# Turning the last 20 input tiles of an attention-and-FFN kernel by transposing DMAs instead of TensorE

## What was changed

Tiles 12 to 31 of `x` (block 3's on) are turned by a DMA transpose from `xn` into `xnT`, issued by SyncE at given slots (`TURNED_AT`); their slots on TensorE and the evictions to `xnT` on VectorE are gone. The four tiles of `x2` for the first FFN block, which were slots too (`tp2`), are turned by DMA transposes in steps 26, 27, 43 and 44. Where a step has two units, the first is now always evicted by VectorE and the second by ScalarE; in the steps that had a turn, ScalarE evicted both. The second group's layernorm (`LN_ONE`) goes over steps 18 to 27 of its group rather than 18 to 23. The loads of the down weights start at step 37 rather than 40, pause at the end of the lead and go on at the FFN's step 5 rather than 1. The sums of weights of the FFN's second block (`BUILD_AT`, `STORE_AT`) lie in other steps.

```diff
     for blk in (2, 3):
...
-        for u, unit in enumerate(keys + vals if blk == 2 else vals + keys):
-            if u % 4 == 2:
-                ahead.append(tp(4 * (blk + 1) + u // 4))
-            ahead.append(unit)
+        ahead += keys + vals if blk == 2 else vals + keys
...
-    turn_at = {(1, 3, 5, 6)[j] + first: 20 + 4 * b + j for b, first in enumerate((0, 24, 32)) for j in range(4)}
...
             step.append(units[u])
-            if u in turn_at:
-                step.append(tp(turn_at[u]))
-        if turned2 < 4 and K == (30, 32, 39, 40)[turned2]:
-            step.insert(1, ("tp2", turned2, None, None, None, None, None, None))
-            turned2 += 1
...
-        turns = any(what[0] in ("tp", "tp2") for what in step)
         for k, what in enumerate(step):
-            two = not turns and len(step) > 1
-            eng = "dve" if what[0] in ("tp", "tp2") or two and k == 0 else "act"
+            eng = "dve" if len(step) > 1 and k == 0 else "act"
...
+TURNED_AT = {NAHEAD - 16 * (2 - b) + 3 + 2 * j: 12 + 4 * b + j for b in range(2) for j in range(4)}
+TURNED_AT.update({NAHEAD + first + j: 20 + 4 * b + j for b, first in enumerate((0, 24, 32)) for j in range(4)})
...
-        _s, _n = TP_AT[_T] - 5, TP_AT[_T] - 2
+        _p = TP_AT[_T] if _T < 12 else [p for p, T in TURNED_AT.items() if T == _T][0]
+        _s, _n = _p - 5, _p - 2
...
-LN_ONE = {18: [("stat", 0, 0), ("stat", 0, 1)],
-          20: [("stat", 1, 0), ("var", None, 0), ("stat", 1, 1), ("var", None, 1)],
-          21: [("res", None, 0), ("res", None, 1), ("st3", None, 0)],
-          22: [("out", None, 0), ("st3", None, 1)], 23: [("out", None, 1)]}
+LN_ONE = {18: [("stat", 0, 0)], 19: [("stat", 0, 1)], 20: [("stat", 1, 0), ("var", None, 0)],
+          21: [("stat", 1, 1), ("var", None, 1)], 22: [("res", None, 0)], 23: [("res", None, 1)],
+          24: [("st3", None, 0)], 25: [("st3", None, 1)], 26: [("out", None, 0)], 27: [("out", None, 1)]}
...
+TURN_AHEAD = {26: 0, 27: 1, 43: 2, 44: 3}
...
+    def wait_turned(eng, T):
+
+        if T < 12:
+            wait_copied(eng, [TP_AT[T]])
+        else:
+            eng.wait_ge(q_xT[T % 4], 16 * (T // 4 - 2))
...
@@ normalize(T), ScalarE: the buffer of xn
-                if T >= 4:
+                if T >= 16:
+                    wait_turned(a, T - 4)
+                elif T >= 4:
                     a.wait_ge(pe_slot, TP_AT[T - 4] + 1)
...
@@ down weights, GpSimd's queue
-                if K >= LEAD - WD_EARLY:
+                if 0 <= K - 37 < WD_EARLY:
 
                     g.wait_ge(pe_slot, STEP_SLOTS[K][0])
-                    load_wd(K - LEAD + WD_EARLY)
+                    load_wd(K - 37)
...
-                if n == 0 and 1 <= u <= 16:
-                    if u == 1:
+                if n == 0 and 5 <= u <= 20:
+                    if u == 5:
                         g.wait_ge(pe_slot, NSLOT)
                     g.wait_ge(pe_gate, u + 1)
-                    load_wd(WD_EARLY + u - 1)
+                    load_wd(WD_EARLY + u - 5)
...
@@ SyncE's queue
+            def turn_x(T):
+
+                sp.wait_ge(act_xn, T + 1)
+                sp.wait_ge(pe_slot, LAST_UNIT[T // 4 - 2] + 1)
+                sp.dma_start_transpose(xnT_part(T), xn[T % 4][:, :]).then_inc(q_xT[T % 4], 16)
+
             def turn_x2(T):
 
-                sp.wait_ge(pe_up, NHT * (T // 4))
+                if T >= 4:
+                    sp.wait_ge(pe_up, NHT * (T // 4))
                 sp.wait_ge(dve_x2, T + 1)
                 sp.dma_start_transpose(x2T_part(T), x2[T % 2][:, :]).then_inc(q_x2T[T % 2], 16)
...
-            for blk in (2, 3):
-                store_qk(blk, 0)
-                store_qk(blk, 1)
+            for p in range(NAHEAD - 32, NAHEAD):
+                if p in TURNED_AT:
+                    turn_x(TURNED_AT[p])
+                if SLOTS[p].kind == "qk" and SLOTS[p].i == 3:
+                    store_qk(SLOTS[p].blk, SLOTS[p].which)
```

More of the change, by code:

```diff
@@ L163, in slot_order @@
         units += [val(blk, j, c) for blk in pair for j in range(4) for c in range(2)]
-    turn_at = {(1, 3, 5, 6)[j] + first: 20 + 4 * b + j for b, first in enumerate((0, 24, 32)) for j in range(4)}
     steps, at = [], 0
-    turned2 = 0
     for K in range(LEAD):
@@ L218 @@
 TP_AT = {s.T: p for p, s in enumerate(SLOTS) if s.kind == "tp"}
-TP2_AT = {s.T: p for p, s in enumerate(SLOTS) if s.kind == "tp2"}
 FIRST_V = {s.blk: p for p, s in reversed(list(enumerate(SLOTS))) if s.kind == "v"}
-LAST_UNIT = {s.blk: p for p, s in enumerate(SLOTS) if s.kind not in ("tp", "tp2")}
+LAST_UNIT = {s.blk: p for p, s in enumerate(SLOTS) if s.kind != "tp"}
 DIRECT = (8, 27)
@@ L269 @@
           25: [("st3", None, 0)], 26: [("st3", None, 1)], 27: [("out", None, 0)], 28: [("out", None, 1)]}
-SCALE, SCALE_ONE = {21: (0,), 22: (1,)}, {20: (0, 1)}
+SCALE = {21: (0,), 22: (1,)}
+TURN_AHEAD = {26: 0, 27: 1, 43: 2, 44: 3}
 TURN_AT = {24: (0, 1), 28: (2,), 29: (3,)}
@@ L304, in ln_scales @@
     G, off = group_of(K)
-    return [] if G is None else [(G, d) for d in (SCALE_ONE if G == 1 else SCALE).get(off, ())]
+    return [] if G is None else [(G, d) for d in SCALE.get(off, ())]
 def av_of(K):
@@ L364, in build @@
     q_bs = {name: [sem(f"q_bs_{name}{g}") for g in range(3)] for name in STORED}
+    q_xT = [sem(f"q_xT{i}") for i in range(4)]
     q_x2T = [sem(f"q_x2T{i}") for i in range(2)]
@@ L492, in copied_to @@
             return xnT_part(s.T), turned[s.bank][:, :]
-        if s.kind == "tp2":
-            return x2T_part(s.T), turned[s.bank][:, :]
         if s.kind == "v":
@@ L555, in slot_ready @@
                     t.wait_ge(act_xn, s.T + 1)
-                elif s.kind == "tp2":
-                    t.wait_ge(dve_x2, s.T + 1)
                 elif s.kind == "qkn":
@@ L560, in slot_ready @@
                 elif s.kind == "qk":
-                    wait_copied(t, [TP_AT[4 * s.blk + j] for j in range(4)])
+                    for j in range(4):
+                        wait_turned(t, 4 * s.blk + j)
                 else:
-                    wait_copied(t, [TP_AT[4 * s.blk + s.j]])
+                    wait_turned(t, 4 * s.blk + s.j)
                     t.wait_ge(q_w[4 + s.c], 16)
@@ L586, in slot @@
                 slot_ready(p)
-                if s.kind == "tp2":
-                    return turn(turned[s.bank], x2[s.T % 2]).then_inc(pe_slot, 1)
                 if s.kind == "tp":
@@ L668, in gate @@
                 if ht == 0:
+                    for d in range(2):
+                        t.wait_ge(q_x2T[d], 32 * (n + 1))
                     if n == 0:
                         wait_copied(t, range(NAHEAD, NSLOT))
-                    else:
[L672 to L677, removed]
+                    elif n == 1:
+                        t.wait_ge(act_cp, 4)
+                    else:
+                        t.wait_ge(dve_add, adds(n - 1, 6, 0))
                 elif n < NBLK - 1:
@@ L993, in layernorm2 @@
                     v.wait_ge(pool_B, 4 * G + 2 + d + 1)
[L994 to L997, removed]
+                    if n >= 2:
+                        v.wait_ge(q_x2T[d], 16 * (n // 2))
                     v.tensor_scalar(x2[d][:, :], xt[:, :], mvB[:, 2 * (4 + s):2 * (4 + s) + 1],
@@ L1421, in _ @@
                         store_v(3, 1)
+                if K in TURN_AHEAD:
+                    turn_x2(TURN_AHEAD[K])
                 for K_, c in av_of(K):
@@ L1426, in _ @@
                     if i == 0:
-                        sp.wait_ge(act_xn, 32)
-                        sp.wait_ge(pe_slot, TP_AT[31] + 1)
+                        for T in range(28, 32):
+                            wait_turned(sp, T)
                     load_wgu(i)
```

## What the kernel has to compute

```python
# x: (16, 2048, 1024) f32; LN has no scale or shift
x = x + LN(attn(LN(x), Mq, Mk, Mv))
x = x + LN(ffn(LN(x), w_gate, w_up, w_down))

# attn: 8 heads, K = 64, V = 128
scores = einsum('bhqk,bhck->bhqc', q, k)
att = softmax(scores / 8, axis=1)     # over the QUERIES, of scores seen as (B*H, C, C)
att4 = att.reshape(B, C, H, C)        # a plain reshape: heads and queries mix
out = einsum('bqhc,bhcd->bqhd', att4, v)
# ffn: int32 weights times 1/127, hidden 3072
h = silu(x @ wg.T) * (x @ wu.T);  ffn = h @ wd.T
```

## The kernel as it stood

| | before |
|---|---|
| median of 3 runs | 1658.72 us (1655.46 to 1935.91) |
| the profiled execution's own time | 1656.89 us |
| its span (slowest core, 7) | 1655.3 us |
| spans of the cores | 1643.5 to 1655.3 us |
| TensorE busy | 1606.1 us, 97% |
| VectorE / ScalarE busy | 1083.8 us, 65% / 809.4 us, 49% |
| moved by DMA | 313.83 MB, mean 190 GB/s |

### Profiler output for the unedited kernel

The page is one execution under the profiler, slowest core; times in us unless marked ns, Lnnn a source line. Parts: engine busy times, 40 slices in busy tenths (PEclk is TensorE's granted clock), DMA queues, the critical chain, the costliest instruction groups (busy, mean ns, idle before and its releaser), DMA issues.

```text
span 1655.3 us, 34841 instructions; the slowest of 8 cores (1643.5 to 1655.3 us)
## 1 busy us (share of the span) xinstructions
PE 1606.1 (97%) x10981; PEld 820.6 (50%) x10981; DVE 1083.8 (65%) x2272; ACT 809.4 (49%) x985; POOL 138.4 (8%) x284
## 2 busy tenths in 40 slices
PE   7999989889999999999999999999999999999997
PEld 4544544444554555555555555555455545544443
DVE  5444475646574788677767776777677767776455
ACT  3335676645543555465546553655465645531221
POOL 2111021111100000000000000000000000000001
PEclk8999999999999999999999999999999999999998
DMA  9899978699967767875677577856865777546534
GB/s 193 179 210 182 192 169 148 141 211 229 242 180 186 209 193 234 210 224 156 199 210 210 154 199 188 240 163 186 229 191 168 199 187 198 177 140 198 178 115 165
DMA packets 201823, 313.83 MB, mean 190 GB/s; under 512 B 44336, under 2 KB 115632, under 8 KB 200624
## 3 DMA queue, kind: packets, MB, share of 16 engines
q1 hardware_dynamic: 122192, 224.03, 47.4%
q10 hardware_dynamic: 62208, 64.52, 14.8%
q0 software_dynamic: 17248, 23.07, 11.1%
HBM read 284.82 MB, written 54.53 MB: 205 GB/s over the span
## 4 chain that ended last, share of the span: by engine, by line
PE 87%; DMA 6%; DVE 2%; issue 2%; ACT 1%; SPq 1%; POOL 0%; DVEq 0%; ACTq 0%; POOLq 0%
PE F L697 19%; PE F L685 19%; PE F L741 15%; PE O L659 12%; PE S L640 7%; PE F L595 5%; PE F L601 3%; PE F L720 3%; DMA wgu<-gu_bf 2%; PE O L595 2%; DMA vt<-v_d 2%; PE O L601 1%; PE O L685 1%; DMA wq<-mq 1%; PE tp L568 1%
## 5 line engine op out<-in xcount | busy, mean ns | idle before, releaser
L826 ACT ACTIVATE E<-S 128x2048 bf16<-128x2048 f32 x256 | 480.5, 1877 | 454.5 <-PE S L642 450.2
L697 PE MATMUL F<-x2T,wgu 128*128 128x512 bf16 x1536 | 363.0, 379 | 0.4 <-DVE y L1049 0.4
L685 PE MATMUL F<-x2T,wgu 128*128 128x512 bf16 x1440 | 343.2, 382 | 8.5 <-DMA wgu<-gu_bf 7.9
L659 PEld LDWEIGHTS O<-vt,E 128*128 128x128 bf16 x4096 | 267.8, 98 | 115.0 <-issue 8.4
L659 PE MATMUL O<-vt,E 128*128 128x128 bf16 x4096 | 308.8, 220 | 2.3 <-DVE y L953 2.0
L685 PEld LDWEIGHTS F<-x2T,wgu 128*128 128x128 bf16 x1440 | 127.4, 98 | 209.6 <-issue 79.8
L697 PEld LDWEIGHTS F<-x2T,wgu 128*128 128x128 bf16 x1536 | 143.0, 98 | 144.0 <-issue 1.0
L971 DVE TENSOR_SCALAR vt<-vt,rsx 128x512 bf16<-128x512 bf16 x477 | 166.9, 351 | 54.9 <-DVE rsx L961 44.5
L1133 DVE TENSOR_TENSOR hT<-th,F 128x512 bf16<-128x512 f32 x192 | 132.0, 688 | 102.8 <-PE F L697 100.6
L741 PE MATMUL F<-wd_sb,hT 128*128 128x512 bf16 x840 | 190.5, 380 | 0.0
L640 PE MATMUL S<-qk 64*128 64x512 bf16 x512 | 154.1, 381 | 3.8 <-ACT E L826 3.8
(11 more groups left out here) (110 smaller groups left out, 1393.5 us busy)
## 6 DMA issues: line engine op xcount, KB each, us to landing
wgu<-gu_bf SPq DMA_DIRECT2D x192, 512.0 KB, 5.8
vt<-v_d ACTq DMA_DIRECT2D x412, 128.0 KB, 5.0
wd_sb<-bset SPq DMA_DIRECT2D x21, 1536.0 KB, 9.7
x<-x SPq DMA_DIRECT2D x32, 512.0 KB, 8.7
out<-x SPq DMA_DIRECT2D x31, 512.0 KB, 7.1
gu_bf<-gu POOLq DMA_DIRECT2D x24, 512.0 KB, 14.9
xl<-x ACTq DMA_DIRECT2D x20, 512.0 KB, 13.5
vt<-v_d SPq DMA_DIRECT2D x65, 128.0 KB, 8.1
```

Source lines behind the costliest of these rows:

```text
L659: mm = t.matmul(O[d][:, 128 * h:128 * (h + 1)], E[:, col + 128 * d:col + 128 * (d + 1)], v_[:, 128 * h:128 * (h + 1)], start=j == 0 and h ...
L685: mm = t.matmul(bank[:, :], wgu[:, lo:lo + 128], x2T[:, 512 * dt:512 * (dt + 1)], start=dt == 0, stop=dt == 7)
L697: mm = t.matmul(F[1][:, :], wgu[:, lo:lo + 128], x2T[:, 512 * dt:512 * (dt + 1)], start=dt == 0, stop=dt == 7)
L826: a.activation(to, S[:, :], AF.Exp, scale=0.125, accum_out=accx[:, K % 16:K % 16 + 1]).then_inc(act_exp, 1)
```

## Timing with the edit

The kernel now needs 1.3% more time.

The changed kernel takes 1678.84 us as the median of 6 runs (1675.24 to 1687.06). Its ratio to the kernel before is 1.0133, with a 95% interval of 1.0097 to 1.0168: about 22 us slower. (Beside these runs the chip disturbed some executions of the kernel before, up to 1935.91 us; the ratio leaves those out.) The profiled execution took 1677.85 us, with spans from 1646.0 us on core 4 to 1676.2 us on core 7.

The account below looks back on a forecast made before the run. TensorE was taken as the limit to about 140 us, then TensorE, ScalarE, VectorE and transfers in turn until the first FFN step; 1658.7 - 10.8 (turns removed) + 4 (`wgu` wait, late transposes) = about 1652 us, range 1641 to 1664.

Parts of the forecast that it names:

- What is removed: Before the first FFN step: 24 turns off TensorE, 10.8 us, and 24 evictions off VectorE, 16.6 us; most counted as gain.
- What is added: On SyncE's queue: 24 transposing DMAs landing in 3.1 to 12.3 us, median 4.2, issued some 15 us ahead; few waits.
- the full engines of that stretch: DMA engines taken as full at 80 to 120 us and loaded 0.78 at 200 to 240 us.
- Each turn holds SyncE: On SyncE's queue: about 1.6 us of issue for each transposing DMA, with no term in the sum for work behind it.
- The wait for `wgu` behind the lead: At 360 to 400 us: a wait of up to 7.9 us grows a little; 4 us given back there and to late transposes.
- The other side: Transposes land after 15 us, each group of four holds TensorE 3 to 5 us, `wgu` loads slip further; about 1672 us.

## Looking back

### Why the prediction was wrong

The kernel was forecast to be 7 us faster, 1652 us with a range of 1641 to 1664; it became about 22 us slower, 1678.8 us. The main cause: the 20 DMA turns of `x` run while GpSimd's queue casts the FFN weights, and land after up to 46 us instead of the 3 to 12 us that turns take later in the kernel (22 to 46 us for three turns of block 3 on core 7; the slowest on each of the eight cores took 32.6 to 46.5 us). TensorE then waits for them, 39.1 us on core 7. With all 20 turned by TensorE again the kernel took 1648.0 us, and with 23 of the 24 casts left out of both kernels the changed one was the faster by 19.6 us (1634.8 against 1654.4 us).

**What is removed: 24 turns of 0.45 us, 10.8 us, and 16.6 us of evictions.** Right as a size for TensorE, whose busy time on core 7 fell by 13.9 us where neither kernel had the casts (1607.2 to 1593.3 us). VectorE's fell by 11.0 us only (1083.8 to 1072.8 us, with casts), as it took over evictions of units from ScalarE. With the casts left out, where the turns come in time, the whole change gains 19.6 us; with only the turns of `x` undone, the rest of it gains about 8 us, which leaves some 11 us for the 20 turns, against 9.0 us by 20 x 0.45. That the rest gains as much without casts is assumed in this difference.

**What is added: transposing DMAs of about 1.6 us of issue and 4.2 us, at most 12.3, until landed; issued 15 us ahead, few would be waited for.** This is the step that failed. The durations were read from turns after 477 us, where no casts run, and applied to turns at 84 to 297 us, beside the casts. The prediction named the full engines of that stretch and then kept the landing time all the same. Measured in the changed kernel: issue up to 27.6 us, landing up to 45.9 us, on core 7. The lead was not at fault for block 3, whose first turn was issued 24 us ahead of its reader (84.3 to 108.2 us) and took 37.2. Moving the casts away from this stretch, and nothing else, brought the landings on the same core from 22.0 to 45.9 us down to 4.8 to 16.1 us. It was not the DMA share as such: in the kernel before, at a share of 1.02 without casts (480 to 510 us, core 7), three turns landed after 4.4 to 6.2 us, and with the casts moved away the share on core 3 was still 1.04 from 80 to 120 us, where the turns issued up to 135 us landed after 18.4 us at most.

**Each turn holds SyncE for about 1.6 us, and nothing waits for that.** That failed as well; the sum had no term for it. The next turn and the `v` loads of attention stand behind a turn in the same program. In the changed kernel the last turn of block 5 landed within 7.8 us on core 7, but SyncE was held for 27.4 us by the three ahead of it, and TensorE waited 11.9 us. With only tiles 20 to 31 of `x` turned by DMA, four turns held SyncE for 34 us on core 3, VectorE waited 9.4 us for a `v` tile, and the kernel still took 1671.6 us.

**The wait for `wgu` behind the lead would grow, 4 us given back there and to late turns.** The wait did not grow: in the changed kernel no core has it, where the kernel before has 3.3 to 7.9 us. On core 7 TensorE is full from 360 to 400 us, and part of the loss comes back: the first FFN matmul came 31.4 us later, the end 20.9. That it is gone goes at least in part with the kernel being late by then, an inference and not a test: without the casts, where the kernel is not late, seven of the eight cores have it again, 2.6 to 6.2 us, against 2.3 to 7.8 us in the kernel before without them. With the 20 turns of `x` back on TensorE it is 0 to 4.3 us. It is not for the casts, since it stayed in the kernel before without them. What each of the moved steps does to it was not tried apart.

**The other side: turns that land after 15 us and hold TensorE 3 to 5 us a group, 1672 us.** That turns land late and hold TensorE was what happened, but in size it was short, since single waits on core 7 were 12 to 13.5 us, and the range of 1641 to 1664 us left its 1672 us out. It saw the `wgu` loads slip further, which they did not. Nor did it count that the granted clock fell to 0.50, that is 1.2 GHz, in each of the three long waits on core 7: 16 matmuls behind the first took 5.05 us, against 3.62 us ahead of it.

The rule of the Trainium skill that bears on this stands in its page DMA: Bandwidth & Descriptors, section "Queues, rings and completion order": an engine takes turns between the queues that have work for it, one packet at a time. The profile shows packets but not whose turn it was: the 24 DMA turns added 25344 packets under 512 B, 1056 for each, and in the kernel before the casts' queue took 48.7% of the engines' time for 6.66 of the 22.64 MB moved from 84 to 200 us (core 7). The arbitration itself is shown by no run here.

The Trainium skill, in its page Advanced Engine Details and Errata, section "X-Bar Transpose (TRN2)", has such transposes as fast as regular DMAs. In time to land they were not, and the measurement decides: with the casts left out, a turn of 256 KB landed after 8.1 us and plain loads and stores of 512 KB after 4.1 to 5.8 us (medians, 84 to 200 us, core 7).

What stays open: what about the casts slows the turns, and why their issue suffers most. The median landing of all turns from 84 to 200 us was 13.7 us beside the casts and 8.1 us without (core 7), while plain loads went from 14.4 to 5.4 us; it is the issue, up to 27.6 us for a turn, and the few turns of 22 to 46 us that stand out. The place behind the stores does not explain them: with the stores issued behind the turns of block 3, these still took 23.5 to 37.8 us on core 7, the median rose on the seven other cores, and the kernel took 1698.4 us.

### What to carry to other kernels

The landing time of a DMA belongs to the stretch in which it was measured, and to the transfers that run beside it. Before a step of the compute path is handed to the DMA engines, see which queues are at work where the step will run, and not the share alone: at a share of 1.02 without casts a transpose landed in at most 6.2 us, at 1.0 to 1.3 beside casts in up to 46 us. Each turn so moved gained 0.45 us of TensorE, and three single waits on core 7 cost 12 to 13.5 us apiece. Work on a queue whose program also issues the loads of the inner loop delays those loads by its own issue time. And a bundle of edits is worth taking apart: here the part beside the headline was worth 8 us, hidden under a loss of 31.

### What the runs showed of the hardware

- Issuing a transposing DMA held SyncE for 1.4 us at the median and 6.6 us at most without the casts, and for 3.5 us at the median and 27.6 us at most beside them (core 7, the 20 turns of `x`). Plain stores of `q` and `k` issued in that stretch held it 0.4 to 2.2 us; right behind four turns in a row, with the stores moved there, 4.7 and 6.4 us.
- A full DMA share does not say how late a DMA lands: at 1.02 without casts turns landed after 4.4 to 6.2 us (480 to 510 us, core 7 of the kernel before).
- The DMA engines can look busier and move less: a share of 1.29 with 133 GB/s beside turns and casts (120 to 160 us), against 1.02 and 181 GB/s in the kernel before in the same stretch.
- In the kernel before, the casts cost next to nothing (ratio 0.9987 with 23 of 24 left out), though they filled the engines (share 1.01 and 1.02 from 80 to 160 us) and without them loads of `x` landed after 3.6 us instead of 13.8 us (medians, 84 to 200 us, core 7). Late loads cost only where something waits for them.
